# Expert biases placed in PSUM by ScalarE, products reordered with two row buffers, weights split in four pieces

### Which function is being tuned?

```python
x = x + tanh(g_xattn[0]) * attention0(layernorm(x), ctx)
x = x + tanh(g_ffn[0]) * ffn0(layernorm(x))     # 8 experts, top 2
x = x + tanh(g_xattn[1]) * attention1(layernorm(x), ctx)
x = x + tanh(g_ffn[1]) * ffn1(layernorm(x))     # 8 experts, top 4

# ffn0, for each expert e
h = relu(x @ W1[e] + b1[e])                     # 256 -> 1024
y = h @ W2[e] + b2[e]                           # 1024 -> 256
out = out + y * w[e]

# ffn1, for each expert e
gate, up = split(x @ Wgu[e].T + bgu[e])         # 256 -> 512 + 512
gate = minimum(gate, 7); up = clip(up, -7, 7)
act = (up + 1) * gate * sigmoid(1.702 * gate)
y = act @ Wd[e].T + bd[e]                       # 512 -> 256
out = out + y * combine[e]
```

### What was edited?

ScalarE copies the expert's bias row, loaded to all 128 partitions from DRAM, into the PSUM banks of the first and second product before the matmuls, which accumulate onto it (start is false); three matmuls ahead of each expert stage open these banks. The products with ones are gone, and so are the split of the biases and its way through DRAM. The transposed rows have two buffers; the step of a tile is now: first half of the first product, hidden transposes of the tile before, row transposes of the tile after, second half of the first product, and then the second product of the tile before, which was a step later. VectorE copies the second product's result out. The gate's GELU writes into two banks instead of one. Weights are split in four pieces, each with its own count, 1024 columns each in the first layer; in the second the columns that no product reads are left out (3072 are split instead of 4096). Of the three kinds of product the ones with the low part of the stationary operand come last.

```diff
+USED = tuple(W2AT + k * D for k in KH)
+STRETCHES = tuple((0, WIDE, W2AT, W2AT + (u - W2AT) // 2, u) for u in USED)
+PARTS = 4
...
+        xTs = [(xT_hi[:, :], xT_lo[:, :])] + [tuple(
+            t[:, :, :].rearrange("p k n -> p (k n)") for t in (q_hi, q_lo))]
...
-            def load_raw(e):
-                pool.dma_start(raw[:, :], tile_of(a["weights"][bass.ds(e, 1)])
+            def load_raw(e, l):
+                pool.dma_start(raw[:, 0:USED[l]],
+                               tile_of(a["weights"][bass.ds(e, 1), :, 0:USED[l]])
                                ).then_inc(raw_loaded, 16)
-            def split(slot, e):
+            def split(slot, e, l):
                 gate(pool, bias_loaded, e * 16)
-                pool.dma_start(w_bias[0:2, slot, :].bitcast(F32), split_bias[:, bass.ds(e, 1), :]
-                               .rearrange("h a n -> h (a n)")).then_inc(bias_loaded, 16)
+                pool.dma_start(w_bias[:, slot, :], a["biases"][bass.ds(e, 1), :].partition_broadcast(P)
+                               .rearrange("p a n -> p (a n)")).then_inc(bias_loaded, 16)
                 gate(pool, raw_loaded, (e + 1) * 16)
-                pool.tensor_scalar(w_hi[:, slot, :], raw[:, :], 1.0, 1.0, ALU.mult,
-                                   ALU.mult).then_inc(hi_done, 1)
-                gate(pool, hi_done, e + 1)
-                gate(pool, bias_loaded, (e + 1) * 16)
-                pool.tensor_tensor(w_lo[:, slot, :], raw[:, :], w_hi[:, slot, :].bitcast(F32),
-                                   ALU.subtract).then_inc(split_done, 1)
-            load_raw(0)
+                for part in range(PARTS):
+                    cols = slice(STRETCHES[l][part], STRETCHES[l][part + 1])
+                    pool.tensor_scalar(w_hi[:, slot, cols], raw[:, cols], 1.0, 1.0, ALU.mult,
+                                       ALU.mult).then_inc(hi_done, 1)
+                    gate(pool, hi_done, e * PARTS + (part + 1))
+                    pool.tensor_tensor(w_lo[:, slot, cols], raw[:, cols],
+                                       w_hi[:, slot, cols].bitcast(F32),
+                                       ALU.subtract).then_inc(split_done, 1)
+                    if part == 0:
+                        pool.wait_ge(bias_loaded, (e + 1) * 16)
+                        pool.sem_inc(bias_there, 1)
+            load_raw(0, 0)
...
                 def row_part(t):
-                    need(act, hid_ready, (t.at + MBASE[l]) * 2)
+                    need(act, hid_ready, (t.at + (MBASE[l] - 1)) * 2)
                     need(act, mT_ready, t.at + MBASE[l] + 1)
-                    act.activation(xT_hi[:, :], ps[:, 0, 0:D], ACT.Copy).then_inc(mT_hi_done, 1)
+                    act.activation(xTs[t.par][0], ps[:, 0, 0:D], ACT.Copy).then_inc(mT_hi_done, 1)
+                def bias_to(cols, slot, at, done):
+                    act.activation(cols, w_bias[:, bass.ds(slot, 1), at[0]:at[1]].rearrange(
+                        "p a n -> p (a n)"), ACT.Copy).then_inc(done, 1)
+                def first_bias(t, half, slot):
+                    if l == 0:
+                        need(act, (hid_dve, hid_act)[half], t.at)
+                    else:
+                        need(act, up_done, t.at * 2 + (half - 1))
+                    bias_to(ps[:, 1 + half, :], slot, (half * SC, half * SC + SC),
+                            (bias_a, bias_b)[half])
+                def second_bias(t, slot):
+                    need(act, y_done, t.at + MBASE[l])
+                    bias_to(ps[:, 5, 0:D], slot, (WIDE, BCOLS), bias_y)
+                experts_of, stretch = {}, []
+                def expert_of(t):
+                    return act.value_load(tab[0:1, EXPERT, bass.ds(t.at, 1)], min_val=0,
+                                          max_val=E - 1)
                 def step(j, s):
-                    t, n, h_t, y_t = [row_tile(l, j, s, lag) for lag in (0, -1, 1, 2)]
-                    if y_t:
-                        need(act, y_scattered[y_t.slot8], y_count(l, y_t))
-                        need(act, y_ready, y_t.at + (MBASE[l] + 1))
-                        act.activation(y[:, y_t.slot8, :], ps[:, 5, 0:D], ACT.Copy
-                                       ).then_inc(y_done, 1)
+                    if not stretch or stretch[-1] is not j:
+                        stretch.append(j)
+                        experts_of.clear()
+                    t, n, h_t = [row_tile(l, j, s, lag) for lag in (0, -1, 1)]
+                    for lag, tile in ((0, t), (-1, n), (1, h_t)):
+                        if tile and s - lag not in experts_of:
+                            experts_of[s - lag] = expert_of(tile)
+                    if t:
+                        first_bias(t, 1, experts_of[s] & 1)
                     if h_t:
+                        second_bias(h_t, experts_of[s - 1] & 1)
                         for h in range(halves):
                             need(act, hT_ready, h_t.at * halves + (HBASE[l] + h + 1))
                             act.activation(hT_hi[:, h * SC:(h + 1) * SC], ps[:, 3 + h, :],
                                            ACT.Copy).then_inc(hT_hi_done, 1)
+                    if n:
+                        row_part(n)
                     if t and l == 0:
                         need(act, hT_ready, t.at * 2)
                         need(act, hid_ready, t.at * 2 + 2)
                         act.activation(hid[:, SC:WIDE], ps[:, 2, :], ACT.Relu
                                        ).then_inc(hid_act, 1)
-                    if t and l == 1:
-                        need(act, glu_hid, t.at * 2)
-                        for h in range(2):
+                    for h in range(2):
+                        if t and l == 1:
                             half = slice(h * GH, (h + 1) * GH)
-                            if h and n:
-                                row_part(n)
+                            need(act, glu_hid, t.at * 2 + (h - 1))
                             need(act, gate_done, t.at * 2 + (h + 1))
-                            act.activation(ps[:, GLU_BANK, half], gate_s[:, half],
+                            act.activation(ps[:, GLU_BANK + h, 0:GH], gate_s[:, half],
                                            ACT.Gelu_apprx_sigmoid).then_inc(glu_done, 1)
-                    if n and not (t and l == 1):
-                        row_part(n)
+                        if h == 0 and n:
+                            act.wait_ge(bias_there, experts_of[s + 1] + (l * E + 1))
+                            first_bias(n, 0, experts_of[s + 1] & 1)
...
+                act.wait_ge(banks_open, l + 1)
+                act.wait_ge(bias_there, l * E + 1)
+                first_bias(Tile(None, 0), 0, 0)
...
+                def gate_and_up(t, h):
+                    half = slice(h * GH, (h + 1) * GH)
+                    need(dve, hid_ready, t.at * 2 + (MBASE[1] * 2 + h + 1))
+                    dve.tensor_scalar(gate_s[:, half], ps[:, 1 + h, 0:GH], 7.0, None,
+                                      ALU.min).then_inc(gate_done, 1)
+                    need(dve, glu_hid, t.at * 2 + (h - 1))
+                    dve.tensor_scalar(up_s[:, half], ps[:, 1 + h, GH:2 * GH], 7.0, -7.0,
+                                      ALU.min, ALU.max).then_inc(up_done, 1)
+                def gated(t, h):
+                    half = slice(h * GH, (h + 1) * GH)
+                    if h == 0:
+                        need(dve, hT_ready, t.at + HBASE[1])
+                    need(dve, up_done, t.at * 2 + (h + 1))
+                    need(dve, glu_done, t.at * 2 + (h + 1))
+                    dve.scalar_tensor_tensor(
+                        out=hid[:, half], in0=up_s[:, half], scalar=1.0,
+                        in1=ps[:, GLU_BANK + h, 0:GH], op0=ALU.add, op1=ALU.mult
+                    ).then_inc(glu_hid, 1)
                 def step(j, s):
-                    t, n, h_t = [row_tile(l, j, s, lag) for lag in (0, -1, 1)]
+                    t, n, h_t, y_t = [row_tile(l, j, s, lag) for lag in (0, -1, 1, 2)]
                     place = place_of(n) if n else None
+                    if y_t:
+                        need(dve, y_scattered[y_t.slot8], y_count(l, y_t))
+                        need(dve, y_ready, y_t.at + (MBASE[l] + 1))
+                        dve.tensor_copy(y[:, y_t.slot8, :], ps[:, 5, 0:D]).then_inc(y_done, 1)
+                    if h_t and l == 1:
+                        gated(h_t, 1)
+                    if t and l == 0:
+                        need(dve, hT_ready, t.at * 2)
+                        need(dve, hid_ready, t.at * 2 + 1)
+                        dve.tensor_scalar(hid[:, 0:SC], ps[:, 1, :], 0.0, None, ALU.max
+                                          ).then_inc(hid_dve, 1)
+                    if t and l == 1:
+                        gate_and_up(t, 0)
                     if h_t:
                         for h in range(halves):
                             need(dve, hT_hi_done, h_t.at * halves + (HBASE[l] + h + 1))
```

(159 more changed lines are left out.)

2 lines of the change are left out of this document (1 added, 1 removed).

### Where does the old version spend its time?

How to read it: one execution, slowest core, us unless ns; L and a number is a source line. 1 busy time by engine, 2 the same in 40 slices (tenths; PEclk the granted TensorE clock), 3 DMA queues, 4 the chain that set the end, 5 groups by cost and what they waited for, 6 DMA issues and landing times.

```text
span 1285.8 us, 28958 instructions
## 1 busy us (share of the span) xinstructions
PE 1037.5 (81%) x6610; PEld 925.0 (72%) x6611; DVE 700.9 (55%) x2015; ACT 402.0 (31%) x910; POOL 530.7 (41%) x631
## 2 busy tenths in 40 slices
PE   1799997088969989981889995399999999699930
PEld 1688886078969979981788885288888888588820
DVE  3367775723323323337587885466666666366636
ACT  1244443022313323320354552133333333233310
POOL 5124444735555165423235666153415422552100
PEclk8699997589989999995897997699999999899975
DMA  7001111332303222214122322231311231231147
GB/s 227 9 22 58 52 42 55 133 109 76 124 30 123 79 95 99 99 25 110 50 68 85 100 80 91 87 109 52 115 52 47 107 116 59 95 108 59 38 150 255
DMA packets 62539, 112.17 MB, mean 87 GB/s; under 512 B 19239, under 2 KB 48423, under 8 KB 60244
## 3 DMA queue, kind: packets, MB, share of 16 engines
q0 software_dynamic: 13424, 64.85, 14.0%
q1 hardware_dynamic: 40932, 38.73, 10.7%
q10 hardware_dynamic: 8064, 7.38, 1.7%
HBM read 72.68 MB, written 38.24 MB: 86 GB/s over the span
## 4 chain that ended last, share of the span: by engine, by line
PE 69%; DVE 11%; issue 5%; POOL 5%; DMA 4%; ACT 3%; SPq 1%; POOLq 1%; DVEq 1%; ACTq 0%
PE ps L1293 45%; PE ps L1360 5%; PE ps L1451 5%; PE ps L1424 4%; PE ps L1285 4%; POOL w_lo L516 3%; DMA x<-attended 2%; PE ps L1317 1%; PE ps L1384 1%; POOL w_hi L512 1%; PE ps L1329 1%; DVE xT_lo L1039 1%; PE ps L1440 1%; DVE key_lo L866 1%; DVE xt L904 1%
## 5 line engine op out<-in xcount | busy, mean ns | idle before, releaser
L644 POOL DMA_INDIRECT results<-ysb,y_at x110 | 107.2, 974 | 401.6 <-ACT ysb L777 207.3
L1179 DVE TENSOR_TENSOR hT_lo<-ps,hT_hi 128x512 fp32r<-128x512 f32 x149 | 99.5, 689 | 240.3 <-ACT hT_hi L783 240.3
L1293 PE MATMUL ps<-w_hi,xT_hi 128*128 x440 | 186.6, 424 | 2.9 <-DVE xT_lo L1162 2.9
L1293 PE MATMUL ps<-w_hi,hT_hi 128*128 x596 | 177.6, 298 | 3.5 <-DVE hT_lo L1179 3.5
L1293 PE MATMUL ps<-w_lo,xT_hi 128*128 x440 | 176.5, 401 | 0.0
L1293 PE MATMUL ps<-w_hi,xT_lo 128*128 x440 | 176.3, 401 | 0.0
L1293 PE MATMUL ps<-w_lo,hT_hi 128*128 x596 | 168.3, 282 | 0.0
L1293 PE MATMUL ps<-w_hi,hT_lo 128*128 x596 | 168.0, 282 | 0.0
L516 POOL TENSOR_TENSOR w_lo<-raw,w_hi 128x4096 fp32r<-128x4096 f32 x16 | 143.5, 8972 | 5.0 <-POOL w_hi L512 4.2
L1451 PE MATMUL ps<-ident,probs 128*128 128x128 f32 x596 | 96.9, 277 | 29.8 <-POOL w_lo L516 28.6
L1293 PEld LDWEIGHTS ps<-w_hi,hT_hi 128*128 128x128 f32 x596 | 113.4, 190 | 5.4 <-issue 4.3
(11 more groups left out here) (187 smaller groups left out, 2280.5 us busy)
## 6 DMA issues: line engine op xcount, KB each, us to landing
raw<-in_weights POOLq DMA_DIRECT2D x17, 2048.0 KB
xm<-dispatched SPq DMA_DIRECT2D x110, 132.0 KB
raw<-results SPq DMA_DIRECT2D x16, 512.0 KB, 4.7
attended<-x ACTq DMA_DIRECT2D x32, 128.0 KB, 1.7
ysb<-results SPq DMA_DIRECT2D x16, 256.0 KB, 2.8
xt<-in_x SPq DMA_DIRECT2D x16, 128.0 KB, 2.1
x2in<-attended SPq DMA_DIRECT2D x16, 128.0 KB, 2.1
x<-attended SPq DMA_DIRECT2D x16, 128.0 KB, 5.3
```

What stands on the lines that cost most here:

```text
L644: pool.indirect_dma_start(out=results[l], out_offset=bass.IndirectOffsetOnAxis(ap=y_at[:, t.slot8:t.slot8 + 1], axis=0), in_=y[:, t.slot8, ...
L1179: dve.tensor_tensor(hT_lo[:, h * SC:(h + 1) * SC], ps[:, 3 + h, :], hT_hi[:, h * SC:(h + 1) * SC].bitcast(F32), ALU.subtract).then_inc(hT_ ...
L1293: mm = pe.matmul(out, lhs, rhs, start=start and n == 0 and m == 0, stop=stop and n == len(terms) - 1 and m == 2)
```

### What were the times without the change?

| | before |
|---|---|
| median of three runs | 1285.67 us (1283.5 to 1287.46) |
| the profiled execution's own time | 1287.42 us |
| its span | 1285.8 us |
| PE busy | 1037.5 us, 81% |
| DVE busy | 700.9 us, 55% |
| ACT busy | 402.0 us, 31% |
| POOL busy | 530.7 us, 41% |
| mean granted TensorE clock | 0.893 |

### Faster or slower?

New time over old: 1.0125, so slower.

The changed kernel takes 1301.84 us (median of 4, 1300.04 to 1303.41) against 1285.95 us before (median of 4): a ratio of 1.0125, 95% interval 1.0104 to 1.0146. It is 16 us slower, where 61 us faster was forecast. Its profiled execution has a span of 1298.5 us, against 1285.8.

A forecast was written before the change was run, and what follows sets the result against it. TensorE's issue stream was taken to bound the expert stages, so removed work counts by issue spacing: 1285.7 - 64 - 22 + 20 + 7 = about 1226 us, less a little start-up: 1225 us, 1192 to 1252 in 8 of 10 cases.

The forecast's parts named there:

- the start-up: Start of the kernel: the split and store of the biases go, taking a little off about 1226 us, to 1225 us.
- what the bias products cost: TensorE, both expert stages: each of 110 tiles drops two 0.23 us starts and one of 0.12 us, 64 us in all.
- the waits at changes of expert: TensorE's four waits for the weights' low half, 28.6 us together: splitting in quarters gives about 22 us back.
- the first layer's term: Before the second product, VectorE's ReLU and two subtractions outlast the gap: TensorE waits 0.5 us in 39 tiles, 20 us.
- the second layer's slack: Before the second product, one ScalarE copy and one subtraction barely fit: 0.1 us in each of 71 tiles, 7 us.
- The forecast's other side: Copies into PSUM, result copy and shorter lag close a wait loop: over 0.8 us more per tile, near 1300; slower 0.04.

### Why was the prediction wrong?

The forecast was 1225 us (its terms add up to 1226.7, written as 1226, and a little was taken off for the start-up), 61 us faster; the kernel became 16 us slower (ratio 1.0125, 1.0104 to 1.0146). The main cause is the register work of TensorE's sequencer, which the new order laid open at the start of each step: with the load of the expert number moved ahead of the second product, and nothing else, the changed kernel takes 1261.24 us in place of 1301.84.

**Right: what the bias products cost.** The forecast valued them at the spacing of starts, 0.23 and 0.12 us, together 0.58 us a tile, not at their busy time. With the bias copies alone, in the old order, first-layer tiles fell from 7.33 to 6.77 us. In the second layer no run shows it by itself.

**Right in kind, too small: the waits at changes of expert.** Forecast was 22 us back. The tiles at which TensorE waited for new weights were 35 us longer than their neighbours before, and 2 us after: 33 us. But part of that was owed to the slower tiles. With the two edits that brought the tiles down to 7.09 and 5.03 us (expert number loaded early, first layer's subtractions ahead of the ReLU) these tiles are 19 us longer again, and TensorE waits 17.0 us for bias copies, which wait for GpSimd. With the weights split in one piece and tiles of 6.77 and 5.65 us they were 38 us longer. So at these shorter tiles the splitting in pieces saves about 19 us, somewhat less than the forecast 22.

**Right in kind, half in size: the first layer's term.** The forecast took 0.5 us in each of 39 tiles for a ReLU and two subtractions ahead of the second product. That wait is there, 0.6 us a tile (23.6 us), and with the subtractions moved ahead of the ReLU the kernel takes 1287.61 us and the tile 7.32 in place of 7.84. But a tile lost 1.07 us against the 6.77 of the old order with bias copies. Loading the expert number early took 0.25 us of that too. With both edits 7.09 us are left, 0.3 more than 6.77. The trace has them as 0.2 us before the second product, which still starts only behind VectorE's second subtraction, and 0.1 us for the second group of matmuls that now follows transposes.

**Wrong: the second layer's slack.** This is the step that failed. The forecast took 0.1 us in each of 71 tiles, by adding up ScalarE's and VectorE's durations against TensorE's. Those sums were about right: in the step looked at, VectorE is done with the low half at 1003.64, and the second product starts at 1003.78 where it could have at 1003.73. What it lacked was TensorE's own sequencer. A tile without bias products should take 5.47 - 0.58 = 4.89 us; it took 5.71. Of these 0.82 us, 0.56 are the gap before the first matmul of each step and 0.11 the wider spacing of the two matmuls behind it. In the changed kernel the load starts at 1004.7 us, the last matmuls ahead of it end their starts at 1005.32, and the next starts at 1005.88. In the kernel before, the load of the same kind started 2.2 us before the queued matmuls ran out. With the early load the second layer's tile is 5.03 us; the 0.14 us left over 4.89 are about 0.1 for the second group behind transposes and 0.05 before the second product. Why the sequencer's lead shrank to 0.6 us is argued, not shown by a run: it waits for the second product's operand and can only then queue that product. The first layer fits this: its second product has 24 matmuls instead of 12, and the gap at the step's start is 0.15 us there.

The Trainium skill, "Perfetto Trace Analysis", section "Sequencer Loop", says that a sequencer pushes engine instructions into a queue and executes control instructions itself. The trace agrees: in the kernel before, the load at 1003.1 us ran while the array had matmuls to start until 1005.35. The Trainium skill, "DMA: Bandwidth & Descriptors", section "Latency and other measured facts", gives about 600 ns as the floor of a tensor_load; here the load instruction shows 0.30 us, and 0.6 us pass from its start to the check behind it.

**Left out: the loop's ends.** At 14 places, where the loop body of eight tiles begins, repeats or is left (5 in the first layer, 9 in the second), TensorE loads two expert numbers instead of one, and at most of them it branches. This cost under 0.2 us before, behind queued work, and costs 1.2 to 1.3 us after at most of them, about 15 us more in all. That it is the loads and the branch is read from where it stands in the trace and from its staying at 6.88 us when the other loads were moved; no run took it away. With the loads doubled in the old order it was just at these places that the tiles grew, by about 1.2 us.

The budget, against the kernel before, in us:

| term | forecast | measured |
|---|---|---|
| bias products gone | -64 | -64, by the spacing of starts; shown by a run in the first layer |
| waits for weights | -22 | -33 |
| first layer, 39 tiles | +20 | +42 (1.07 each) |
| second layer, 71 tiles | +7 | +58 (0.82 each) |
| loop ends | 0 | +15 |
| sum in the expert stages | -59 | +18 (the stages: 698.6 to 713.6, +15) |

The first two tiles of each stage, which became shorter against their neighbours, account for the difference between 18 and 15.

**The forecast's other side** gave 1300 us, by a loop of waits among the engines that is longer than TensorE's step. (Its 0.8 us in each of 110 tiles would give 1313 us; 1300 needs 0.7.) The time was met by luck, the mechanism wasn't: with the biases left out altogether (no copies, no waits for them) the changed kernel takes 1299.79 us, ratio 1.0128 against 1.0125. Such a loop does exist in the old order: bias copies alone gave 1279.6 us, because second-layer tiles rose to 5.65 us through a chain of result copy, bias copy, high half, low half and gate on VectorE and ScalarE.

That the old order hides the work is shown by adding to it: a second load and a second register wait in each step of the kernel before cost 5 us in all, not the 66 us that 0.6 us in each of 110 tiles would come to.

### What carries over to other kernels?

When a step of a saturated engine is reordered, mark where its sequencer loads registers, computes addresses or waits, and ask how much queued engine work stands in front of that point once the last wait before it is released. Put register loads ahead of the instruction that is going to wait anyway. A short, just-in-time group at the end of a step leaves the sequencer no lead, and "issue" in the waits together with a constant gap at one place in each step was its sign here.

A wait that is gone from a kernel that became slower is not yet cured: 2 us at the changes of expert became 19 us when the tiles became shorter.

### What did the runs show of the hardware?

- TensorE's sequencer was 2.2 us ahead of the array in the old order and 0.6 us in the new one, at the same load. A load of one value from an on-chip table into a register held it for 0.6 us (0.30 us for the load itself; once 0.52, and 0.8 to the check).
- Starts of 512-column matmuls are 0.23 us apart within a group, but the first two after a group of transposes are 0.32 apart (0.31 to 0.32 in the kernel before), and a second product's first two are 0.22 apart (0.20 before) in place of 0.12. A first product right behind a second one starts at the usual 0.23. So each further group of 512-column matmuls behind transposes cost about 0.1 us.
- ScalarE copies 512 columns from SBUF to PSUM in 0.60 us, the same as the other way (0.60).
- With a gap of 0.56 us in each step of 5.7 us the granted clock stayed at 1.00 (the 2.4 GHz level) from 900 to 1000 us.
- With both edits, after TensorE had stood for 8.5 us at a change of expert, the granted clock was 0.50 (the 1.2 GHz level) from 378 to 382 us, with 512-column starts 0.43 us apart, and 1.00 again from 386 to 400 us.
